# A mixture-of-experts and attention kernel: further blocks counted first, 288 places per block, and ones written by ScalarE

**Trace summary.** The page is one execution under the profiler, slowest core; times in us unless marked ns, Lnnn a source line. Parts: engine busy times, 40 slices in busy tenths (PEclk is TensorE's granted clock), DMA queues, the critical chain, the costliest instruction groups (busy, mean ns, idle before and its releaser), DMA issues.

```text
span 625.7 us, 11104 instructions
## 1 busy us (share of the span) xinstructions
PE 542.2 (87%) x3792; PEld 400.7 (64%) x3793; DVE 407.3 (65%) x998; ACT 277.4 (44%) x656; POOL 210.1 (34%) x233
## 2 busy tenths in 40 slices
PE   5788999999999993389999899999999799899930
PEld 2468999999999992166544344444435388888830
DVE  3678878888877751655787656767306587876610
ACT  2434444444544421132037447575463066576730
POOL 5251405325143032659010511202010257577550
PEclk9789999999999997689999869999999799899985
DMA  8853746557367122409600500000003456576730
GB/s 308 291 183 112 203 148 153 147 174 184 105 153 197 32 27 29 160 4 190 112 2 2 91 12 3 2 3 1 2 0 136 129 131 151 144 158 165 163 42 4
DMA packets 49421, 66.49 MB, mean 106 GB/s; under 512 B 6016, under 2 KB 37248, under 8 KB 49344
## 3 DMA queue, kind: packets, MB, share of 16 engines
q1 hardware_dynamic: 37936, 48.46, 25.2%
q0 software_dynamic: 11424, 17.25, 15.5%
HBM read 46.62 MB, written 13.70 MB: 96 GB/s over the span
## 4 chain that ended last, share of the span: by engine, by line
PE 67%; DVE 13%; issue 5%; DMA 4%; ACT 4%; POOL 1%; DVEq 1%; SPq 1%; ACTq 0%; POOLq 0%
PE banks L794 20%; PE banks L865 10%; PE banks L1127 6%; PE banks L1098 6%; PE banks L869 5%; PE banks L1035 4%; PE banks L1028 4%; PE banks L1110 3%; DVE w_lo L1422 2%; PE banks L849 2%; DVE hot L1415 2%; PE banks L800 1%; ACT gated_y L1242 1%; PE banks L1153 1%; DMA got<-rows,from_row 1%
## 5 line engine op out<-in xcount | busy, mean ns | idle before, releaser
L1311 ACT ACTIVATE probs<-banks 128x512 f32<-128x512 f32 (+3 forms) x192 | 83.3, 489 | 87.6 <-PE banks L1098 85.0
L1686 DVE TENSOR_REDUCE maxes<-banks 128x2 f32<-128x1024 f32 (+2 forms) x96 | 89.3, 955 | 32.7 <-PE banks L1035 24.0
L1422 DVE TENSOR_TENSOR w_lo<-stage,w_hi 128x512 fp32r<-128x512 f32 (+1 forms) x200 | 90.8, 504 | 20.9 <-ACT w_hi L1186 20.1
L1186 ACT ACTIVATE w_hi<-stage 128x512 fp32r<-128x512 f32 (+1 forms) x200 | 83.6, 485 | 2.2 <-DMA stage<-in_w 2.2
L735 POOL DMA_INDIRECT res<-gated_y,to_row x24 | 37.8, 1574 | 139.0 <-ACT gated_y L1242 114.4
L794 PE MATMUL banks<-xg_hi,w_hi 128*128 128x320 f32 (+2 forms) x328 | 81.4, 329 | 2.8 <-issue 1.6
L865 PE MATMUL banks<-w_hi,a_hi 128*128 128x256 f32 (+1 forms) x296 | 78.3, 294 | 6.1 <-DVE a_hi L1520 5.1
L794 PE MATMUL banks<-xg_lo,w_hi 128*128 128x320 f32 (+2 forms) x328 | 76.9, 316 | 0.0
L794 PE MATMUL banks<-xg_hi,w_lo 128*128 128x320 f32 (+2 forms) x328 | 76.5, 314 | 0.0
L865 PE MATMUL banks<-w_lo,a_hi 128*128 128x256 f32 (+1 forms) x296 | 73.5, 278 | 0.0
L782 POOL TENSOR_SCALAR_AFFINE_SELECT probs<-probs 128x512 f32<-128x512 f32 x32 | 20.3, 635 | 141.3 <-ACT probs L1311 141.3
(11 more groups left out here) (194 smaller groups left out, 819.9 us busy)
## 6 DMA issues: line engine op xcount, KB each, us to landing
stage<-in_w SPq DMA_DIRECT2D x48, 512.0 KB, 5.6
stage<-in_ffn_w SPq DMA_DIRECT2D x36, 256.0 KB, 3.9
rows<-rows SPq DMA_DIRECT2D x2, 1056.0 KB, 6.5
rows<-rows SPq DMA_DIRECT2D x2, 1024.0 KB, 5.0
q_st<-qk_hi SPq DMA_DIRECT2D x32, 64.0 KB, 5.1
k_st<-qk_hi POOLq DMA_DIRECT2D x32, 64.0 KB, 4.8
xT<-in_xT SPq DMA_DIRECT2D x2, 512.0 KB, 4.0
tok<-res SPq DMA_DIRECT2D x2, 512.0 KB, 4.4
```

The lines of the kernel that those rows point to most:

```text
L1186: ins = act.activation(dst, src, ACT.Copy)
L1311: act.activation(probs_of(u, step)[:, j, c0:HALF], exp_bank[n % EXP_BANKS][:, c0:HALF], ACT.Exp, scale=float(C) ** -0.5).then_inc(by_scala ...
L1422: ins = dve.tensor_tensor(lo, src, f32(hi), ALU.subtract)
L1686: dve.tensor_reduce(maxes[:, u % 2, 2 * pr:2 * pr + 2, i % QT, c], out[:, :].rearrange("p (h t) -> p h t", h=2)[:, :, 0:w], AX_X, ALU.max) ...
```

**Old kernel.**

| what | us |
|---|---|
| runs of the kernel | 626.08, 630.39, 642.07 (median 630.39) |
| the profiled execution, its own time | 627.27 |
| its span from first to last instruction | 625.7 |
| L0's experts, start of the first up products to the last `gated_y` | 35.8 to 241.2 |
| from there to the first projection | 241.2 to 272.2 |
| attention | 272.2 to 475 |
| L1: routing and experts | 475 to 602 |
| end | 602 to 625.7 |

**Task.**

```python
x = x + moe_gated(group_norm(x))      # 8 experts, F=1024: (silu(x w1) * (x w3)) w2, the 2 best of 8 per token
t = x as tokens
t = t + attention(layer_norm(t))      # 16 heads of 16 channels, causal
t = t + moe_gelu(layer_norm(t))       # 8 experts, F=512: gelu(x w1) w2, the 2 best of 8 per token
```

**Change tried.**

1. `further_blocks` first loads the number of all further blocks (a ninth element of `ran_before`, for which `extra2`, `earlier` and `extra_of` have one row more) and enters the loop over experts only if it is above zero. Inside, the nested copies become one body in an inner loop; the one-hots of a further block take their slice of `places` at a register's offset.
2. L0's blocks have 288 places (`9 * P // 4`) in place of 320. The third tile of places has 32 rows in place of 64. There are still 4 blocks.
3. POOL's two memsets of the stacks' ones go. ACT writes them: for the first two stacks, four ACTIVATEs of 32 partitions by 2048 words behind `o_left` and ahead of `wqkv_hi`; for the third, two behind the last projection. `stack_free` waits for these; `cleared` tells only of the mask.

```diff
+EARLY_ONES = 2
...
-    L0 = Moe("l0", w1_d.shape[2], True, 5 * P // 2)
+    L0 = Moe("l0", w1_d.shape[2], True, 9 * P // 4)
...
     def further_blocks(eng, m, work):
 
-        with eng.Fori(0, E) as e:
-            tokens = eng.value_load(count[0:1, bass.ds(e, 1)], min_val=0, max_val=T)
-
-            def from_block(b, first):
-                with eng.If(tokens > b * m.nb):
-                    if b == 1:
-                        first = eng.value_load(ran_before[0:1, bass.ds(e, 1)], min_val=0, max_val=E * m.further)
-                    work(e, b, first + (b - 1))
-                    if b + 1 < m.blocks:
-                        from_block(b + 1, first)
-
-            from_block(1, None)
+        total = eng.value_load(ran_before[0:1, E:E + 1], min_val=0, max_val=E * m.further)
+        with eng.If(total > 0):
+            with eng.Fori(0, E) as e:
+                tokens = eng.value_load(count[0:1, bass.ds(e, 1)], min_val=0, max_val=T)
+                first = eng.value_load(ran_before[0:1, bass.ds(e, 1)], min_val=0, max_val=E * m.further)
+                with eng.Fori(0, m.further) as b:
+                    with eng.If(tokens > b * m.nb + m.nb):
+                        work(e, b, first + b)
 
     def stack_free(eng, g):
 
-        eng.wait_ge(cleared, 1)
+        eng.wait_ge(stack_ones, 2 * min(g + 1, STACKS))
...
         pool.wait_ge(moe_sems["l0"]["o_left"], 1)
-        for h in range(2):
-            half = k_st[P // 2 * h + P // 4:P // 2 * (h + 1)].rearrange("p a b t -> p (a b t)")
-            link(pool.memset(half.bitcast(F32), 1.0))
-        pool.sem_inc(cleared, 1)
...
+        def ones_of_stack(g):
+
+            for h in range(2):
+                half = slice(P // 2 * h + P // 4, P // 2 * (h + 1))
+                act.activation(k_st[half, g].rearrange("p b t -> p (b t)"), ones[half, 0:1].to_broadcast([P // 4, 2 * T]),
+                               ACT.Copy).then_inc(stack_ones, 1)
+
+        act.wait_ge(moe_sems["l0"]["o_left"], 1)
+        for g in range(EARLY_ONES):
+            ones_of_stack(g)
         act.wait_ge(attn_in, 16 * (2 * KC + 2))
...
+                if n == len(PROJS) - 1:
+                    for g in range(EARLY_ONES, STACKS):
+                        ones_of_stack(g)
...
-                dve.tensor_scalar(out[:, tt, 0:n], places[:, b * n:(b + 1) * n],
+                dve.tensor_scalar(out[:, tt, 0:n], places[:, 0:n] if b is None else places[:, bass.ds(b * n + n, n)],
```

More of the change, by code:

```diff
@@ L311, in build @@
     extra, _ = place("extra", [P, E], F32)
[L312 to L315, removed]
+    extra2, _ = place("extra2", [P, E + 1], F32)
+    earlier, _ = place("earlier", [P, E + 1, E], F32)
+    extra_of, _ = place("extra_of", [P, E + 1, E], F32)
+    ran_before, _ = place("ran_before", [P, E + 1], I32)
     first_full, _ = place("first_full", [P, E], F32)
@@ L402, in build @@
     ident_ready, blank_ready = sem("ident_ready"), sem("blank_ready")
-    group_ready, spare_ready, consts_ready, cleared = (
-        sem("group_ready"), sem("spare_ready"), sem("consts_ready"), sem("cleared"))
+    group_ready, spare_ready, consts_ready, cleared, stack_ones = (
+        sem("group_ready"), sem("spare_ready"), sem("consts_ready"), sem("cleared"), sem("stack_ones"))
     gn_stats, gn_sums, gn_std = sem("gn_stats"), sem("gn_sums"), sem("gn_std")
@@ L649, in _ @@
         link(pool.affine_select(out=earlier[:, :, :], in_=earlier[:, :, :], compare_op=ALU.is_gt, fill=0.0, base=0,
-                                pattern=[[1, E], [-1, E]], channel_multiplier=0))
+                                pattern=[[1, E + 1], [-1, E]], channel_multiplier=0))
         link(pool.memset(v_sb[:, :, :, D:2 * D], 1.0))
@@ L1065, in _ @@
                 if (u, pr, i) == (0, 0, 0):
-                    pe.wait_ge(cleared, 2)
+                    pe.wait_ge(cleared, 1)
                 out = vector_slot(piece)
@@ L1473, in sum_further @@
             for b in range(2, m.blocks):
-                link(dve.tensor_scalar(extra2[:, :], count[:, :], float(b * m.nb), None, ALU.is_gt))
-                link(dve.tensor_tensor(extra[:, :], extra[:, :], extra2[:, :], ALU.add))
+                link(dve.tensor_scalar(extra2[:, 0:E], count[:, :], float(b * m.nb), None, ALU.is_gt))
+                link(dve.tensor_tensor(extra[:, :], extra[:, :], extra2[:, 0:E], ALU.add))
             link(dve.tensor_tensor(extra_of[:, :, :], earlier[:, :, :],
-                                   extra[:, :].unsqueeze(1).to_broadcast([P, E, E]), ALU.mult))
+                                   extra[:, :].unsqueeze(1).to_broadcast([P, E + 1, E]), ALU.mult))
             link(dve.tensor_reduce(extra2[:, :], extra_of[:, :, :], AX_X, ALU.add))
@@ L1484, in crowded_pass @@
         def crowded_pass(m):
-            link(dve.tensor_scalar(extra2[:, :], extra2[:, :], 0.0, None, ALU.is_equal))
+            link(dve.tensor_scalar(extra2[:, 0:E], extra2[:, 0:E], 0.0, None, ALU.is_equal))
             link(dve.tensor_scalar(extra[:, :], extra[:, :], 0.0, None, ALU.is_gt))
-            link(dve.tensor_tensor(first_full[:, :], extra[:, :], extra2[:, :], ALU.mult))
+            link(dve.tensor_tensor(first_full[:, :], extra[:, :], extra2[:, 0:E], ALU.mult))
             link(dve.tensor_tensor(extra[:, :], first_full[:, :], order[:, 0, :], ALU.mult))
@@ L1589, in expert @@
                     if more == 2 and f == 1 and e + 3 < m.passes:
-                        one_hots(m, hot, e + 3, 0, s["hot_ready"])
+                        one_hots(m, hot, e + 3, None, s["hot_ready"])
                         if e + 3 == E:
@@ L1603, in expert @@
                     destination(e + 1, 1 - par)
-            one_hots(m, hot, 0, 0, s["hot_ready"])
+            one_hots(m, hot, 0, None, s["hot_ready"])
             located(0, 0)
             weigh(not m.gated)
-            one_hots(m, hot, 1, 0, s["hot_ready"])
+            one_hots(m, hot, 1, None, s["hot_ready"])
             destination(0, 0)
@@ L1614, in experts @@
             rest_x(0, 0, 1)
-            one_hots(m, hot, 2, 0, s["hot_ready"])
+            one_hots(m, hot, 2, None, s["hot_ready"])
             for f in range(2, min(4, m.nf - 2)):
```

**After the run.** The kernel now needs 4.1% less time.

The changed kernel takes 605.01 us (median of 4 runs, 600.57 to 615.96), beside 631.39 us for the kernel before (4 runs, 626.08 to 642.07). The ratio is 0.9586, with a 95% interval of 0.9478 to 0.9693: 4.1% less. The forecast was 606 us. Medians are of all runs; ratios are of a kernel's undisturbed runs alone, those within 1.5% of its fastest, and stand only where there are enough of them.

A forecast was written before the change was run, and what follows sets the result against it. TensorE was taken to pace L0, with VectorE close behind. Savings of 8.9 + 6.0 + 7.2 = 22.1 us off 627.27 us gave 605.2 us, taken as 606 us; the forecast's own range was 600 to 612 us.

The forecast's parts named there:

- 288 places: In L0, smaller blocks shorten each up-product step to 132.5 ns and VectorE's operations: 8.9 us saved.
- the lower bound: In L0, half of PE's saving turns into longer waits over ACT and DVE pieces: 4 us + 1 us = 5 us.
- The rival of weight loads: In L0, weight loads set the pace, so only DVE's 1.2 us come: 612.9 us; chance 7%.
- The loops behind L0: Behind L0, one register load and one skip replace PE's loop: `o_left` at 245.9 us instead of about 256.3 us.
- the long price of PE's skip: Behind L0, PE's one remaining skip still costs 3.5 us, putting `o_left` at 245.9 us.
- The short skip: Behind L0, PE's shorter jump could be free: `o_left` at 242.6 us, time 602.8 us; chance 10%.
- Ones on ACT: Behind L0, four ACTIVATEs take 7.3 us ahead of `wqkv_hi`; `bn_stats` begins at 256.4 us as before.
- No memset beside VectorE: Layer norm behind L0: without POOL's memsets, eight row operations take 2.7 us instead of 8.76 us; 6.0 us saved.
- The end: Behind L1, without POOL's bare loop, DRAIN's fixed 9.5 us starts right behind the last scatter: 7.2 us saved.
- The rival of an unmoved DRAIN: At the end of the span, DRAIN does not move: 612.4 us; chance 10%.
- The late ones: Behind the last projection, two ACTIVATEs on an idle ACT, priced at nothing; without that cover, 3.7 us.
- An expert over 288: In L0, one expert with 289 tokens makes a further block run bare, some 46 us: 651 us; chance 5%.

The follow-up runs named there:

- first profile: Profile of the changed kernel's run of 615.96 us; span 614.3 us.
- second profile: Profile of a later run of the same changed kernel, 600.67 us; span 599.0 us.

**Why the prediction was right, point by point.**

*288 places.* Forecast 8.9 us, measured 9.1 to 9.4 us, alone and in company. The step of 132.5 ns, half way between the two neighbours' steps, came out exactly, and experts 1 to 4 take 24.1 to 24.2 us. The terms of the sum came out less well. On the chain of L0 the up products take 10.4 us less (44 groups, where 45 were counted), forecast 7.7; `w_lo` takes 3 to 4 us more of it, as in the lower bound, where PE's saving shortens the cover; the other pieces give some 2 us. That the sum is as close as it is, is in part luck. The rival of weight loads is out: PEld is still busy for 22.44 of 24.07 us, and the steps shrank. The Trainium skill (Perfetto Trace Analysis, Identifying the Most-Contended Engine) gives that share, beside another, as a measure of how near TensorE is to its limit; that weight loads then set the pace was the prediction's own inference, and the measurement decides against it.

*The loops behind L0.* `o_left` was put 4.7 us behind by the long price of PE's skip; the ones begin 4.88 us behind, and 4.4 to 5.0 us in the other profiles of this order. The short skip is out. With 272 places, where the same branch is not taken, it costs 86 ns; behind L1, where it is taken, 428 ns. The Trainium skill's reason for such a stall (Runtime: NRT & Kernel Launch, Instruction fetch mechanics), a taken branch to instructions not at hand, would fit the 3814 ns; no run here shows what sets the 3.8 us, nor why L1's branch is so much cheaper.

*Ones on ACT.* Four in 7.70 us (forecast 7.3, with an overlap of 0.1 us each that did not come: they follow each other at 1.93 us), `wqkv_hi` 12.6 us behind (12.0), `bn_stats` 15.8 (15.2), rows ended 22.5 us behind (21.9), the first projection 25.0 (25.0). The whole stage ran by the forecast's order, late by 0.6 us, which the shorter transposes behind it gave back (2.70 us at a granted clock of 1.00; 3.25 us at 0.51 before). `wqkv_lo` began 14.1 us behind, just over the 14 us that was named as a sign of being wrong; that sign was set too near to the forecast's own 13.5 us.

*No memset beside VectorE.* The 6.0 us came, but the step named as their reason, "No memset beside VectorE", credits the wrong part. That rows beside the memset take 8.76 us and rows without it 2.67 us is confirmed, but not all eight are slowed. The six later ones take 0.39 to 0.58 us each, the first two 1.34 and 5.38 us:
```profile
L1361 DVE TENSOR_SCALAR rows<-tok,tok_mv,rstd x2: 1344/3364/5384, 260.4 to 261.7; 128x256 f32<-128x256 f32 x2
```
Each of the two ends 0.15 us behind the end of one of the two memsets (261.60 and 266.91 us): a row that meets a memset stands until it is over. What the forecast didn't ask is where the memset would lie if it stayed: it waits for `o_left`, and with the short loops it ends before the rows begin. The loops alone give 8.7 us here; moving the ones to ACT gives nothing on top and puts 3.9 us ahead of `wqkv_hi` (12.6 in place of 8.7 us behind). I had written that "the gain from DVE's shorter loop is eaten by the ones", and stopped there; the next question was whether the ones were then needed at all.
The Trainium skill (SBUF — State Buffer, Who interferes with whom) says that VectorE shares one pair of SBUF ports with GpSimd under a lock, that `tensor_scalar` can take this pair, and that an instruction with one SBUF input outside those modes does not contend. The trace agrees: the rows are TENSOR_SCALAR, and two of them were held up to a memset's end; `bn_stats` was not, 2.70 us beside the memset and 2.71 us without it.

*The end.* Forecast 7.2 us, measured 7.2 us, by the mechanism assumed: 9.47 us behind the last scatter or behind the queue's arrival, whichever is later. The rival of an unmoved DRAIN is out.

*The late ones.* Priced at nothing for two ACTIVATEs. In the changed kernel PE's wait for the maxima is 0.2 us. With four late ones the cover is too short: the wait is 1.1 us, and the price some 8 us, by way of the clock. "Without that cover, 3.7 us" looked for it in the instructions' length, the wrong place.

*An expert over 288.* No further block ran, as the counts said. But the price of this rival was mis-sized: 46 us were forecast from expert 0's pass, and the bare block cost 93 us in one run. The term left out is what lies ahead of the gather, 41 us; from there on it took some 52 us, of which up to 5 us may be the clock's.

*What the sum left out.* The forecast kept attention at the 204.5 us of the profile before. Its length depends on the run. Stretches from the first projection to the second layer norm, kernel before:
```profile
272.25:476.78 204.53, 195.24 (x1208) 98.68 (x1208) 122.84 (x185) 96.08 (x213) 45.91 (x84) 0.97 0.18 34
```
the changed kernel, first profile:
```profile
256.79:472.48 215.69, 206.22 (x1208) 103.15 (x1208) 123.17 (x185) 100.08 (x215) 46.48 (x85) 0.91 0.17 32
```
and second:
```profile
257.56:458.89 201.33, 191.77 (x1208) 97.25 (x1208) 122.28 (x186) 99.98 (x215) 46.59 (x85) 0.99 0.17 34
```
The same 1208 matmuls; 14.4 us between two runs of one kernel, with a mean granted clock of 0.91 and 0.99. Both kernels spread like this (in one set of runs 622 to 642 us before and 599 to 611 us after), so the spread as such is not the change's. With the second profile's attention the forecast sum would have been 3.2 us lower, and the later medians of 601.2 and 601.6 us fit that. The margin between the profiled time and the median that led from 605.2 to 606 us was of this kind. So it is luck that the median lies within 1 us of the forecast; the 22.3 us of the three stages are not. All three sets of runs with the changed kernel have ratios near 0.959, some 26 us. The 4 us beyond the stages would nearly be filled by attention's 3.2 us; with one profile of the kernel before, that is not shown.

*The chances.* Those added for "faster" (66, 10 and half of 17) come to 84.5%, not 81%.

**What to carry to other kernels.**

When a change removes two obstacles of one wait, ask of each what is left of it once the other is gone: here the memset moved out of the way by itself when the loop ahead of it got short. A loop that runs over nothing still costs its branches on every engine that must pass it, and where it lies bare one test ahead of it pays at once. Before a filler, a DMA or an instruction is moved in a dense stage of TensorE, look at the wait that it makes, however short, and at the granted clock behind it.

**What was not expected of the hardware.**

A stop of TensorE of 1.1 us in a busy stretch was followed by 20.5 us at the 1.2 GHz level and cost some 8 us; six unused matmuls of 0.22 us each in that place kept the 2.4 GHz level and brought the time back. Attention costs about 0.4 us for each us spent at the lower level: 201.3 us with 3.4 us there, 215.7 us with 41.0 us, by the trace's record of the granted clock. Of eight row operations beside POOL's memsets two stood until a memset was over, one of them for 5.38 us, and the others kept their length. Why the changed kernel itself has little of the lower level in two profiled runs and 41 us in another is open.
